# Pacing the indirect row transfers of four routed expert stages by counters of the work beside them

## The chip, the cores and the metric

The kernel runs on one core of a Trainium2 chip. The metric is device time in microseconds (us) from start to end of one launch. Three runs of the kernel before took 1173.87, 1173.54 and 1167.33 us; their median is 1173.54 us.

## The reference

The input is 8 sequences of 256 tokens, 128 features each, 2048 tokens in all. Six residual blocks follow one another:

```python
x = x + 0.5 * _L0_ffn_ref(_layernorm(x), ...)    # 8 experts, best 2, swiglu
x = x + _L0_attn_ref(_layernorm(x), ...)         # 8 heads, each query keeps its 25 best keys
x = x + 0.5 * _L0_ffn_ref(_layernorm(x), ...)    # the same weights again
x = x + 0.5 * _L1_ffn_ref(_layernorm(x), ...)    # 8 experts, best 2, relu
x = x + _L1_attn_ref(_layernorm(x), ...)         # 16 heads against 256 fixed source rows
x = x + 0.5 * _L1_ffn_ref(_layernorm(x), ...)
```

In each of the four expert blocks a gate picks two of eight experts for every token and weighs their two outputs by a softmax.

## The kernel before

**Tiling.** The 2048 tokens are 16 tiles of 128 rows, in four chunks of four tiles. Each expert block is worked in two parts. One chunk goes through all eight experts whatever its gate says ("dense": D0 to D3, one per expert block). The other three chunks, 12 tiles, are sorted by expert ("sorted": S0 to S3).

**A sorted stage.** The normalized rows of 12 tiles lie in the SBUF buffer `xnS`. VectorE works out, for each token and each of its two experts, a row number in a DRAM table `xs` (`posu`, L1275, in `dve_place`). GpSimd then writes each tile's rows there twice, once per expert, with two indirect DMAs of 64 KB (`pool_scatter`, L1840): 24 transfers for 12 tiles. SyncE loads the table back in 19 blocks of 256 rows (`load_x_block`, L1975), and TensorE transposes each block (L363), runs the two layers (L375, L388), and VectorE adds a bias into `ysb` (L1334), which ScalarE stores to a DRAM table `ys` (L902). When all of `ys` is stored, GpSimd fetches each tile's two result rows back with two indirect DMAs (`pool_gather`, L1852), 24 again, into `yg`, which has room for 8 tiles. VectorE adds them to `x` (`dve_combine`, L1352 and L1357).

**Order.** Every engine's program is one list written out by hand; an engine never passes an instruction of its own list that waits. The order is S0, first attention with its 64 steps, D1's gate work, S1, D1, the value projections of the second attention (`pe_a1_VT`, `pe_a1_VO`), D2, S2, 32 "pairs" of heads of the second attention, S3, D3. So these indirect transfers lie beside other work:

- the gather of S1 beside D1 (`pe_dense`; its first-layer steps j are L332 and count `F["h"]`, its second-layer steps are L344);
- the scatter of S2 beside the four value steps (L635, counted by `C["VO"]`) and D2;
- the gather of S2 beside the first pairs (L661 scores, L677 product with the values in four steps u of a pair, counted by `C["PV"]`);
- the scatter of S3 beside the last four pairs, 28 to 31, from the moment `posu` of S3 is known;
- the gather of S3 beside D3.

In the kernel before GpSimd sends each of these 24 back to back, once the first may go. In the gathers the first transfer of each tile waits in addition for the room in `yg` (`M["x"]`). Between them GpSimd's list holds small pieces for other engines: variances to the power of minus one half (`pool_rstd` L1825 and L1827, `pool_a1_rstd` L1884 and L1886), a copy of the normalized rows (`pool_a1_keep`, L1897, which the pair 8 needs first), and the closing normalization of a chunk (`pool_a1_end`, L1901 to L1916).

**What waits for the transfers.** SyncE's list of a sorted stage sends the weight loads of the first six blocks (L1970), then waits until all 24 scatters have landed, then loads the first six row blocks:

```python
for n in range(NBLK):
    load_w(e, g.k, g.w0 + n, ...)
    if n == XSLOTS - 1:
        e.wait_ge(s_sc, 16 * 2 * GT * (g.i + 1))
        for k in range(XSLOTS):
            load_x_block(e, g, k)
```

`load_w` itself waits until the weight buffer's last user is done: for the sixth block of S2 that is expert 5 of D2. VectorE waits for gathered tiles at fixed places: S1's tiles 0 to 3, 4 to 7 and 8 to 11 at its steps j = 5, 8 and 12 of D1; S2's at pairs 2, 6 and 7; S3's one per step from step 5 of D3 on.

Of the kernel before, what the change touches and what calls it, by code (L numbers as in the profile page):

```python
# [16 lines left out]
CT = 4  # L17
CN = CT * P
NC = NT // CT
E = 8  # L20
# [8 lines left out]
GT = 3 * CT  # L29
# [27 lines left out]
def build(nc, packed, packed_b, x_in, out):  # L57
    ctx = ExitStack()
    with ctx:
        def sb(name, cols, dt=F32, rows=P):  # L60
            return ctx.enter_context(nc.sbuf_tensor(name, [rows, cols], dt))
# [4 lines left out]
        def sems(stage, names):  # L66
            return {n: sem(f"{stage}_{n}") for n in names.split()}

        def after(e, s, n):

            if n > 0:
                e.wait_ge(s, n)
# [8 lines left out]
        def cst(name, a=0, b=None, rows=slice(0, P)):  # L81
# [58 lines left out]
        VO = sb("VO", H1 * 2 * W1)  # L140
# [48 lines left out]
        F = sems("all", "comb cT cTe b2 b2x h ev vc hb y x")  # L189
# [4 lines left out]
        C = sems("a1", "stats mv veps rstd xn T xT q rr mn ex eq sq ss ln rs qn S e PV den acc "  # L194
                       "stats2 mv2 end x bv bve VT VTe VO VOe VOo keep")
# [52 lines left out]
        S1 = Sorted(1, [Part(4, 1, 0, 0, 1, 1), Part(5, 1, 1, 1, 1, 1), Part(6, 1, 2, 2, 0)], E + NBLK)  # L248
        D1 = Dense(1, Part(7, 1, 3, 3, 0, 0, False), E + 2 * NBLK)
        D2 = Dense(2, Part(11, 2, 3, 3, 1, 1), 2 * E + 2 * NBLK)  # L250
        S2 = Sorted(2, [Part(8, 2, 0, 0, 0), Part(9, 2, 1, 1, 0), Part(10, 2, 2, 2, 0)], 3 * E + 2 * NBLK)
        S3 = Sorted(3, [Part(12 + n, 3, ORDER[n], n, 7, 7, False) for n in range(3)], 3 * E + 3 * NBLK, 7)
        D3 = Dense(3, Part(15, 3, ORDER[3], 3, 0, 0, False), 3 * E + 4 * NBLK)
# [315 lines left out]
        PAIRS = FB * NC  # L569
# [1251 lines left out]
        def pool_rstd(e, m):  # L1821
            r, q1 = rstdM[m.q % 4], m.q + 1
            e.wait_ge(R["mv"], q1)
            after(e, R["xn"], m.q - 3)
            e.tensor_scalar(r[:, CT:], mvM[m.q % 4][:, 1:2 * CT:2], LN_EPS, None, ALU.add).then_inc(R["veps"], 1)  # L1825
            e.wait_ge(R["veps"], q1)
            e.tensor_tensor(r[:, 0:CT], r[:, CT:], mhalf[:, :], ALU.pow).then_inc(R["rstd"], 1)  # L1827

        def at(g, t, k):

            return bass.IndirectOffsetOnAxis(ap=posu[g.p][:, k * GT + t:k * GT + t + 1], axis=0)

        def pool_scatter(e, g, lo=0, hi=2 * GT):

            if lo == 0:
                e.wait_ge(M["posu"], g.i + 1)
                after(e, M["bT"], NBLK * g.i)
            for i in range(lo, hi):
                t, k = i // 2, i % 2
                e.indirect_dma_start(xs[:, :], at(g, t, k), xnS[:, g.tile(t)], None).then_inc(s_sc, 16)  # L1840

        def pool_gather(e, g, lo=0, hi=2 * GT):

            if lo == 0:
                for n in range(YSLOTS):
                    e.wait_ge(s_ys[n], 16 * ((g.first + NBLK + YSLOTS - 1 - n) // YSLOTS))
            for i in range(lo, hi):
                t, k = i // 2, i % 2
                if k == 0:
                    after(e, M["x"], GT * g.i + max(t - GY + 1, 0))  # L1850
                y = (t % GY * 2 + k) * D
                e.indirect_dma_start(yg[:, y:y + D], None, ys[:, :], at(g, t, k)).then_inc(s_g[t % GY], 16)  # L1852

        def pool_a0_rstd(e, b):
            e.wait_ge(A["mv"], b + 1)
            e.tensor_scalar(rstd[:, CT:CT + 2], mv[:, 1:4:2], LN_EPS, None, ALU.add).then_inc(A["veps"], 1)
            e.wait_ge(A["veps"], b + 1)
            e.tensor_tensor(rstd[:, 0:2], rstd[:, CT:CT + 2], mhalf[:, 0:2], ALU.pow).then_inc(A["rstd"], 1)
# [7 lines left out]
        def pool_a0(e):  # L1866
            for a in range(8 * B):
                b, r = a // 8, a % 8
                if b + 1 < B and r == 0:
                    pool_a0_rstd(e, b + 1)  # L1870
                if a in NORM_A0:
                    pool_rstd(e, S1.parts[NORM_A0[a]])
                pool_a0_negm(e, a)
                if a < 8 * B - 1:
                    any_select(e, a)
                if a < GT:
                    pool_gather(e, S0, 2 * a, 2 * a + 2)
                if a > RANK_A0:
                    n = a - RANK_A0 - 1
                    pool_scatter(e, S1, n, n + 1)  # L1880

        def pool_a1_rstd(e, c):
            e.wait_ge(C["mv"], c + 1)
            e.tensor_scalar(rstd[:, CT:2 * CT], mv[:, 1:2 * CT:2], LN_EPS, None, ALU.add).then_inc(C["veps"], 1)  # L1884
            e.wait_ge(C["veps"], c + 1)
            e.tensor_tensor(rstd[:, 0:CT], rstd[:, CT:2 * CT], mhalf[:, 0:CT], ALU.pow).then_inc(C["rstd"], 1)  # L1886
# [7 lines left out]
        def pool_a1_keep(e, c):  # L1894
            e.wait_ge(C["xn"], c + 1)
            after(e, C["x"], c - 1)
            e.tensor_tensor(rows4(zacc[c % 2][:, :]), rows4(xn[:, :]), row("a1_bo"), ALU.add).then_inc(C["keep"], 1)  # L1897

        def pool_a1_end(e, c):
            e.wait_ge(C["mv2"], c + 1)  # L1900
            e.tensor_scalar(rstd2[:, CT:2 * CT], mv2[:, 1:2 * CT:2], LN_EPS2, None, ALU.add).then_inc(C["end"], 1)  # L1901
            e.wait_ge(C["end"], 5 * c + 1)
            e.tensor_tensor(rstd2[:, 0:CT], rstd2[:, CT:2 * CT], mhalf[:, 0:CT], ALU.pow).then_inc(C["end"], 1)
            e.wait_ge(C["end"], 5 * c + 2)
            z = zacc[c % 2]
            for t in range(CT):
                i = e.tensor_scalar(z[:, t * P:t * P + P], z[:, t * P:t * P + P], mv2[:, 2 * t:2 * t + 1], rstd2[:, t:t + 1],
                                    ALU.subtract, ALU.mult)
            i.then_inc(C["end"], 1)
            e.wait_ge(C["end"], 5 * c + 3)  # L1910
            e.tensor_tensor(rows4(z[:, :]), rows4(z[:, :]), row("a1_g"), ALU.mult).then_inc(C["end"], 1)
            e.wait_ge(C["end"], 5 * c + 4)
            e.tensor_tensor(rows4(z[:, :]), rows4(z[:, :]), row("a1_b"), ALU.add).then_inc(C["end"], 1)
            e.wait_ge(C["end"], 5 * c + 5)
            to = x[:, chunk(ORDER[c])]
            e.tensor_tensor(to, to, z[:, :], ALU.add).then_inc(C["x"], 1)  # L1916

        def gpsimd_program(e):

            e.memset(qn[:, 0:NBLK * BS // 2], 0.0).then_inc(s_zero, 1)  # L1920
            e.wait_ge(s_mhalf, 1)
            for m in [D0.m] + S0.parts:
                pool_rstd(e, m)
            e.wait_ge(s_fill, 32)
            pool_scatter(e, S0)
            pool_a0_rstd(e, 0)
            pool_a0(e)
            pool_scatter(e, S1, 8 * B - RANK_A0 - 1, 4 * CT)
            pool_rstd(e, D1.m)
            pool_scatter(e, S1, 4 * CT)  # L1930
            pool_gather(e, S1, 0, 3 * CT)
            pool_rstd(e, S2.parts[0])
            pool_gather(e, S1, 3 * CT, 5 * CT)
            pool_rstd(e, S2.parts[1])
            pool_gather(e, S1, 5 * CT)
            pool_rstd(e, S2.parts[2])
            pool_rstd(e, D2.m)
            pool_scatter(e, S2)
            pool_a1_rstd(e, 0)
            pool_a1_keep(e, 0)  # L1940
            pool_gather(e, S2, 0, 4 * CT)
            pool_a1_rstd(e, 1)
            pool_gather(e, S2, 4 * CT)
            pool_a1_keep(e, 1)
            for c in range(NC - 1):
                pool_a1_end(e, c)
                pool_rstd(e, S3.parts[c])
                if c + 2 < NC:
                    pool_a1_rstd(e, c + 2)
                    pool_a1_keep(e, c + 2)  # L1950
            pool_scatter(e, S3)
            pool_a1_end(e, NC - 1)
            pool_rstd(e, D3.m)
            pool_gather(e, S3)


        block = ctx.enter_context(nc.Block())
# [104 lines left out]
        @block.gpsimd  # L2062
        def _(e):
            gpsimd_program(e)
# [98 lines left out]
```

## Time and profile before

| what | value |
|---|---|
| runs of the kernel before | 1173.87, 1173.54, 1167.33 us (median 1173.54) |
| the profiled execution | 1167.31 us, its span 1165.5 us |
| granted TensorE clock, mean | 0.784 of full |
| busy share of PE, DVE, ACT, POOL | 88%, 69%, 45%, 41% |
| indirect scatters | 96, 96.1 us of GpSimd, 1001 ns each |
| indirect gathers | 96, 95.5 us of GpSimd, 994 ns each |

PE is TensorE, PEld its weight loads, DVE VectorE, ACT ScalarE, POOL GpSimd, SP SyncE (SPq its queue). The span runs from the first to the last instruction. Busy shares are averages over stages with different limits. Lines such as L1840 are those of the kernel before. An indirect DMA's time on POOL is the time in which its descriptors are made; the data land later.

### The profile page before, as it was taken

How to read it: one execution, taken by the hardware profiler on the slowest of the kernel's cores; microseconds unless marked ns; L12 is line 12 of the kernel's file. 1: busy time of each engine (PE TensorE's matmuls, PEld its weight loads, DVE VectorE, ACT ScalarE, POOL GpSimd, SP SyncE). 2: the span in 40 equal slices, each digit the busy share in tenths (PEclk: the TensorE clock that was granted, in tenths of full speed). 3: DMA queues.
4: the chain of work that ended last, by engine and by line, in shares of the span. 5: the costliest groups of instructions: out<-in, count | busy, mean ns of one | idle time of the engine just before them, and what ended most of it. 6: DMA issues, size and time to landing. Idle time of an engine off the chain costs nothing.

```text
span 1165.5 us, 17608 instructions
## 1 busy us (share of the span) xinstructions
PE 1028.1 (88%) x5074; PEld 779.7 (67%) x5074; DVE 808.1 (69%) x3081; ACT 524.5 (45%) x1098; POOL 478.9 (41%) x546
## 2 busy tenths in 40 slices
PE   5949969899999998986799886998999999885994
PEld 3628947677777776765598464795666666554973
DVE  5734599999999898988545585325678786764324
ACT  3316633434334333322576431457566566552541
POOL 2260068855556545556600635303504030317125
PEclk9979955555555555555699896999999999998999
DMA  9436417300000000003268320481100000013762
GB/s 310 138 110 193 155 28 204 41 1 1 0 1 1 1 1 0 1 1 110 68 194 238 118 74 32 135 245 51 37 1 1 1 1 1 1 42 105 221 186 70
DMA packets 59423, 90.90 MB, mean 78 GB/s; under 512 B 11056, under 2 KB 40896, under 8 KB 58944
## 3 DMA queue, kind: packets, MB, share of 16 engines
q1 hardware_dynamic: 42240, 67.22, 20.1%
q0 software_dynamic: 6144, 12.60, 3.8%
q10 hardware_dynamic: 10944, 9.97, 2.5%
q8 instruction: 42, 0.69, 0.2%
q14 instruction: 53, 0.43, 0.1%
HBM read 69.93 MB, written 26.11 MB: 82 GB/s over the span
## 4 chain that ended last, share of the span: by engine, by line
PE 44%; issue 11%; POOL 11%; DVE 10%; ACT 2%; DMA 1%; POOLq 0%; DVEq 0%; ACTq 0%
PE bank L677 9%; PE bank L375 6%; PE bank L388 4%; POOL vb L1510 4%; PE bank L661 4%; PE bank L455 3%; POOL hb L1516 3%; PE bank L478 3%; POOL yg L1852 3%; PE bank L643 2%; PE bank L651 2%; PE bank L464 2%; PE bank L332 2%; PE bank L344 2%; PE bank L363 1%
## 5 line engine op out<-in xcount | busy, mean ns | idle before, releaser
L1510 POOL TENSOR_SCALAR vb<-sS,m8s 128x256 f32<-128x256 f32 x126 | 115.9, 931 | 124.4 <-DVE m8s L1469 124.4
L1852 POOL DMA_INDIRECT yg<-ys,posu x96 | 95.5, 994 | 148.7 <-DMA ys<-ysb 122.5
L1469 DVE MAX8 m8s<-sg 128x8 f32<-128x256 f32 x384 | 142.4, 412 | 0.0
L1840 POOL DMA_INDIRECT xs<-xnS,posu x96 | 96.1, 1001 | 84.4 <-DVE posu L1275 56.8
L958 ACT ACTIVATE hb<-sS,negm 128x256 f32<-128x256 f32 x128 | 58.0, 501 | 160.1 <-POOL negm L1864 160.1
L455 PE MATMUL bank<-zacc,exb 16*128 16x256 f32 x256 | 128.0, 661 | 1.2 <-ACT sS L951 0.7
L375 PE MATMUL bank<-xbT,ws 128*128 128x256 f32 x456 | 117.1, 395 | 0.0
L478 PEld LDWEIGHTS bank<-kn,qn 128*128 128x128 f32 x512 | 117.0, 334 | 0.0
L478 PE MATMUL bank<-kn,qn 128*128 128x17 f32 x512 | 110.6, 358 | 0.0
L464 PE MATMUL bank<-pk,hb 128*128 128x128 f32 x256 | 71.4, 435 | 37.3 <-POOL hb L1516 36.3
L1477 DVE MATCH_REPLACE8 sg<-m8s,sg 128x256 f32<-128x256 f32 x256 | 102.6, 407 | 0.0
L464 PEld LDWEIGHTS bank<-pk,hb 128*128 128x128 f32 x256 | 45.8, 216 | 78.8 <-POOL hb L1516 57.0
L332 PE MATMUL bank<-xnT,ws 128*128 128x512 f32 x192 | 96.8, 640 | 1.2 <-ACT VO L1063 0.9
L375 PEld LDWEIGHTS bank<-xbT,ws 128*128 128x128 f32 x456 | 85.1, 200 | 9.5 <-issue 0.5
L455 PEld LDWEIGHTS bank<-zacc,exb 16*128 16x128 f32 x256 | 72.1, 315 | 27.3 <-issue 11.1
L388 PEld LDWEIGHTS bank<-ws,hbM 128*128 128x128 f32 x608 | 79.3, 192 | 6.3 <-issue 1.7
L344 PEld LDWEIGHTS bank<-ws,hb 128*128 128x128 f32 x512 | 63.5, 197 | 28.6 <-issue 20.5
L1516 POOL TENSOR_TENSOR hb<-vb,hb 128x512 f32<-128x512 f32 x63 | 79.9, 1268 | 5.2
L1640 DVE SCALAR_TENSOR_TENSOR zacc<-bank,rden,zacc 128x128 f32<-128x128 f32 x256 | 78.0, 347 | 5.1
L388 PE MATMUL bank<-ws,hbM 128*128 128x128 f32 x608 | 79.7, 275 | 0.8 <-DVE ysb L1334 0.8
L344 PE MATMUL bank<-ws,hb 128*128 128x128 f32 x512 | 64.7, 282 | 12.5 <-DVE x L1307 12.5
L1334 DVE TENSOR_TENSOR ysb<-bank,ws 128x256 f32<-128x256 f32 x76 | 31.7, 421 | 63.3 <-PE bank L388 63.3
(201 smaller groups left out, 1936.8 us busy)
## 6 DMA issues: line engine op xcount, KB each, us to landing
ws<-tab_m SPq DMA_DIRECT2D x46, 450.0 KB, 3.7
ws<-tab_m SPq DMA_DIRECT2D x54, 321.0 KB, 3.8
xb<-xs SPq DMA_DIRECT2D x76, 128.0 KB, 3.7
ys<-ysb ACTq DMA_DIRECT2D x76, 128.0 KB, 3.7
pk<-packed SPq DMA_DIRECT2D x1, 3209.0 KB
tab_m<-packed SPq DMA_DIRECT2D x5, 512.0 KB, 11.8
xs<-qn SPq DMA_DIRECT2D x2, 1216.0 KB, 9.7
ws<-packed SPq DMA_DIRECT2D x8, 256.0 KB, 4.4
```

What stands on the lines that cost most here:

```text
L332: i = e.matmul(u.hid(j, s)[:, :], w[:, f:f + P], xnT[:, chunk(u.c)], start=True, stop=True)
L344: i = e.matmul(bank[2 + x_ % 2][:, t * P:t * P + P], hbD[:, (2 * x_ + a) % 4 * CN + t * P:(2 * x_ + a) % 4 * CN + t * P + P], ws[(u.w0 + x ...
L375: i = e.matmul(g.hid(b, s, a), w[:, f:f + P], xbT[b % 2][:, :], start=True, stop=True)
L388: i = e.matmul(bank[2 + b % 2][:, t * P:t * P + P], hbM[:, half(b)][:, a * BS + t * P:a * BS + t * P + P], ws[(g.w0 + n) % SLOTS][:, w + a ...
L455: i = e.matmul(bank[4 + a % 2][:, n * S:n * S + S], qT[p][r, n * S + qt * P:n * S + qt * P + P], kT[p][r, n * S:n * S + S], start=True, st ...
L464: i = e.transpose(bank[6 + a % 2][:, n * P:n * P + P], pS[:, q:q + P], cst("ident"))
L478: i = e.matmul(bank[2 + g][:, h * W:h * W + W], pT[:, q:q + P], V0[p][:, (t * H0 + h) * W:(t * H0 + h + 1) * W], start=t == 0, stop=t == 1)
L677: i = e.matmul(bank[n % 2][:, j * W1:j * W1 + W1], AT[g % 2][:, a:a + P], VO[:, (2 * h + t) * W1:(2 * h + t + 1) * W1], start=t == 0, stop ...
L1469: e.max(m8s[:, m:m + 8], s).then_inc(A["tk"], 1)
L1510: i = e.tensor_scalar(msk[:, n * S:n * S + S], sS[:, s:s + S], m[:, n, TOPK - 1:TOPK], None, ALU.is_ge)
L1516: e.tensor_tensor(pS[:, q], msk[:, :], eS[:, q], ALU.mult).then_inc(A["p"], 1)
L1852: e.indirect_dma_start(yg[:, y:y + D], None, ys[:, :], at(g, t, k)).then_inc(s_g[t % GY], 16)
```

## The change

Each scatter and gather may now be given a function `beat`, called ahead of a tile's first transfer, which makes GpSimd wait for a count of the work beside it. Five stretches get one: the gather of S1 (`beat_d1`), the scatter of S2 (`beat_values`), the gather of S2 (`beat_first_pairs`), the scatter of S3 (`beat_last_pairs`), the gather of S3 (`beat_d3`). The first attention's stretches (S0, and the scatter of S1) stay as they were. In the gather of S2 the piece `pool_a1_rstd(e, 1)` moves from behind tile 7 to behind tile 3. No transfer, size or buffer changes. (`after(e, s, n)` is a wait for n that is left out where n is 0; `PAIRS` is 32, `E` is 8; `D1.j0`, `D2.j0`, `D3.j0` are the counts of first-layer steps ahead of these stages.)

```diff
-        def pool_scatter(e, g, lo=0, hi=2 * GT):
+        def pool_scatter(e, g, lo=0, hi=2 * GT, beat=None):
...
             for i in range(lo, hi):
                 t, k = i // 2, i % 2
+                if beat and k == 0:
+                    beat(e, t)
                 e.indirect_dma_start(xs[:, :], at(g, t, k), xnS[:, g.tile(t)], None).then_inc(s_sc, 16)
...
-        def pool_gather(e, g, lo=0, hi=2 * GT):
+        def pool_gather(e, g, lo=0, hi=2 * GT, beat=None):
...
                 if k == 0:
                     after(e, M["x"], GT * g.i + max(t - GY + 1, 0))
+                    if beat:
+                        beat(e, t)
...
+        def beat_d1(e, t):
+            e.wait_ge(F["h"], D1.j0 + t + 1)
+
+        def beat_values(e, t):
+            if 2 <= t < 5:
+                e.wait_ge(C["VO"], t)
+            elif t >= 5:
+                e.wait_ge(F["h"], D2.j0 + 2 * t - 9)
+
+        def beat_first_pairs(e, t):
+            after(e, C["PV"], 2 * t)
+
+        def beat_last_pairs(e, t):
+            if t < 6:
+                e.wait_ge(C["PV"], 4 * PAIRS - 14 + 2 * t)
+
+        def beat_d3(e, t):
+            e.wait_ge(F["h"], D3.j0 + min(t + 4, 2 * E))
...
-            pool_gather(e, S1, 0, 3 * CT)
+            pool_gather(e, S1, 0, 3 * CT, beat_d1)
             pool_rstd(e, S2.parts[0])
-            pool_gather(e, S1, 3 * CT, 5 * CT)
+            pool_gather(e, S1, 3 * CT, 5 * CT, beat_d1)
             pool_rstd(e, S2.parts[1])
-            pool_gather(e, S1, 5 * CT)
+            pool_gather(e, S1, 5 * CT, beat=beat_d1)
...
-            pool_scatter(e, S2)
+            pool_scatter(e, S2, beat=beat_values)
             pool_a1_rstd(e, 0)
             pool_a1_keep(e, 0)
-            pool_gather(e, S2, 0, 4 * CT)
+            pool_gather(e, S2, 0, 2 * CT, beat_first_pairs)
             pool_a1_rstd(e, 1)
-            pool_gather(e, S2, 4 * CT)
+            pool_gather(e, S2, 2 * CT, beat=beat_first_pairs)
...
-            pool_scatter(e, S3)
+            pool_scatter(e, S3, beat=beat_last_pairs)
             pool_a1_end(e, NC - 1)
             pool_rstd(e, D3.m)
-            pool_gather(e, S3)
+            pool_gather(e, S3, beat=beat_d3)
```

## Rows read from the trace of the kernel before

**Rows 1.** Timeline of PE, pair 30 and S3's first block: start, us, engine, line, count [idle before].
```profile
1057.22 4.18 PE L677 MATMUL bank<-VO,hb 128*128 128x129 f32 x32
...
1076.59 0.66 PE L363 MATMUL bank<-pk,xb 128*128 128x128 f32 x2 [10.93 <-issue]
```
**Rows 2.** Timeline of POOL, scatter of S3: the fifth and the last of its 24.
```profile
1048.09 0.96 POOL L1840 DMA_INDIRECT xs<-xnS,posu  x1 [0.30 <-issue]
...
1072.07 0.96 POOL L1840 DMA_INDIRECT xs<-xnS,posu  x1 [0.30 <-issue]
```
**Rows 3.** Timeline of SP at S3's start; waits of SP's queue: total us, times, longest.
```profile
1074.33 2.70 SPq L1975 DMA_DIRECT2D xb<-xs  x6
...
SPq L1975 <- DMA xs<-xnS,posu: 24.5, 1, 24.5
```
**Rows 4.** Timelines of POOL (last scatter of S2), PE and SP, D2 into S2.
```profile
739.39 0.96 POOL L1840 DMA_INDIRECT xs<-xnS,posu  x1 [0.31 <-issue]
...
746.21 1.88 PE L332 MATMUL bank<-xnT,ws 128*128 128x512 f32 x4
...
755.00 0.38 PE L363 MATMUL bank<-pk,xb 128*128 128x128 f32 x2
...
730.84 19.56 SPq L1970 DMA_DIRECT2D ws<-tab_m  x6
750.49 2.74 SPq L1975 DMA_DIRECT2D xb<-xs  x6
```
**Rows 5.** Timelines of PE, DVE and POOL, pairs 1 to 8; chain: one gather's landing.
```profile
816.61 4.18 PE L677 MATMUL bank<-VO,sS 128*128 128x129 f32 x32
...
824.45 1.13 DVE L1352 SCALAR_TENSOR_TENSOR x<-yg,pw,x 128x128 f32<-128x128 f32 x4
...
828.05 0.23 POOL L1884 TENSOR_SCALAR rstd<-mv 128x4 f32<-128x4 f32 x1 [3.74 <-DVE mv L1584]
...
851.94 4.18 PE L677 MATMUL bank<-VO,sS 128*128 128x129 f32 x32
...
877.63 0.61 DVE L1640 SCALAR_TENSOR_TENSOR zacc<-bank,rden,zacc 128x128 f32<-128x128 f32 x2
...
1155.27 2.59 DMA yg<-ys,posu
```
**Rows 6.** Timelines of PE and POOL, D1 and the gather of S1's tile 10.
```profile
671.44 3.68 PE L332 MATMUL bank<-xnT,ws 128*128 128x512 f32 x8
...
674.90 1.08 POOL L1852 DMA_INDIRECT yg<-ys,posu  x1 [0.19 <-issue]
```
**Rows 7.** Timelines of PE and POOL, D3 and the gather of S3's tile 0.
```profile
1121.10 2.74 PE L332 MATMUL bank<-xnT,ws 128*128 128x512 f32 x6
...
1126.42 1.08 POOL L1852 DMA_INDIRECT yg<-ys,posu  x1 [33.12 <-DMA ys<-ysb]
```
**Rows 8.** Timeline of POOL, first attention: instructions behind three and two waits.
```profile
381.54 1.87 POOL L1510 TENSOR_SCALAR vb<-sS,m8s 128x256 f32<-128x256 f32 x2 [3.53 <-DVE m8s L1469]
383.49 1.27 POOL L1516 TENSOR_TENSOR hb<-vb,hb 128x512 f32<-128x512 f32 x1
384.73 0.22 POOL L1864 TENSOR_SCALAR negm<-m8s 128x2 f32<-128x2 f32 x1
```
**Rows 9.** Windows: busy us of PE, PEld, DVE, ACT, POOL; PEclk, DMA share, GB/s.
```profile
1065.60:1076.50 10.90, 0.07 (x1) 0.00 (x0) 2.06 (x12) 0.00 (x0) 8.95 (x11) 0.63 0.21 67
...
1080.00:1082.00 2.00, 2.00 (x7) 1.65 (x6) 0.00 (x0) 1.11 (x3) 1.66 (x2) 0.50 0.88 243
1082.00:1084.00 2.00, 2.00 (x14) 1.79 (x13) 0.00 (x0) 1.11 (x3) 0.00 (x0) 0.96 0.27 98
```
**Rows 10.** Page, part 5 (busy us, mean ns | idle before); line L1293 (min/median/max ns).
```profile
L1852 POOL DMA_INDIRECT yg<-ys,posu x96 | 95.5, 994 | 148.7 <-DMA ys<-ysb 122.5
L1840 POOL DMA_INDIRECT xs<-xnS,posu x96 | 96.1, 1001 | 84.4 <-DVE posu L1275 56.8
...
L1293 DVE TENSOR_SCALAR vbM<-vbM x32: 393/426/684, 20.1 to 690.7; 128x512 f32<-128x512 f32 x32
```

## The prediction

> **What bounds the kernel now.** I read the timelines of the five places where an indirect transfer gets a wait, since a wait can cost or save only where the transfer, or what is queued behind it, ends last. Each place needs two looks: when GpSimd sent the tile before, and when the counter that is now waited for reaches its value. Where the counter is first, the wait passes at once; where it is later, the transfer moves, and the question is what lay between the transfer's end and its user.
>
> The one stage boundary that a paced transfer holds up is the start of S3. TensorE ends the last pair, then stands idle for 10.93 us until the first row block [rows 1]. In that time GpSimd is still sending scatters, the last at 1072.07 [rows 2]; SyncE, which must see all 24 landed, stands in one wait of 24.5 us for them and sends the row loads at 1074.33, 2.26 us behind the last scatter's start [rows 3]. TensorE's first transpose at 1076.59 is another 2.26 us behind that. At the start of S2 it is the other way round: the last scatter goes out at 739.39, but SyncE is held by a weight load until 750.4 and sends the row loads at 750.49, and TensorE takes the first block at 755.00, straight behind D2 [rows 4]. There the scatter has some 9 us to spare.
>
> **The change, part by part.**
>
> *Scatter of S3: +6.2 us, on the path.* Tiles 0 to 5 wait for 114, 116, ... 124 finished value steps of 128, four to a pair. 122, for tile 4, is the second step of pair 30 (counted from 0). That pair's products start at 1057.22 and take 4.18 us [rows 1], so half of them are done at 1059.3. From tile 4's first transfer, 16 are left. Their spacing is (1072.07 - 1048.09) / 19 = 1.26 us [rows 2], so the last starts at 1059.3 + 15 x 1.26 = 1078.2, in place of 1072.07. Tile 5 needs 124, the end of pair 30 at 1061.4, and would go at 1061.8 anyway; tiles 6 to 11 have no wait. So the end of the scatter moves by 6.2 us, and with it the whole chain to S3's first transpose. Nothing covers it, since in that gap TensorE and ScalarE already do nothing and VectorE works 2.06 of 10.9 us [rows 9]. Behind the scatter on GpSimd's list stands the closing normalization of the last chunk, which VectorE wants for D3's statistics beside block 4 of S3; it moves by the same 6.2 us as that block. The bounds: 0 if the six counters were early, 6.2 by this count; I take 6.2, since both ends of the sum are rows of the same stretch.
>
> A second cost could hang on this one: TensorE now idles some 17 us instead of 10.93. Its granted clock had fallen within the shorter gap (0.63 over it), is 0.50, 1.2 of 2.4 GHz, until 1082, and 0.96 in the next two microseconds [rows 9]. It can't fall below the level that it already reached, so I add 0.
>
> *Scatter of S2: 0.* Tile 11 now waits for 13 first-layer steps of D2. Step 12 is the first half of the row at 746.21 [rows 4], done at 747.15; the second transfer of that tile starts at 748.4, 9 us later than before. By the 2.26 us above, SyncE would be let go at 750.7, against 750.49, and the first transpose could start at 752.9. TensorE gets there at 755.00. The cover is 2 us; each microsecond beyond it would be S2's. Behind the scatter on GpSimd stands a small power (`pool_a1_rstd`), whose input VectorE makes only beside block 1 of S2.
>
> *Gather of S2 and the moved power: 0.* Tile 3 waits for 6 value steps, the second step of pair 1: the row at 816.61, half done at 818.7 [rows 5]. Its second transfer starts at 820.0 and lands 2.59 us later, at 822.6; VectorE takes tiles 0 to 3 at 824.45. Cover 1.8 us. The power that moved from behind tile 7 to behind tile 3 waited 3.74 us for VectorE before and starts when it did, at 828.05, so that tiles 4 to 11 follow it. The last of them waits for 22 value steps, the middle of the row at 851.94, and is out by some 856; VectorE wants it beside pair 7, and the copy queued behind it is first wanted ahead of 877.63 [rows 5], some 20 us later.
>
> *Gathers of S1 and S3: 0.* In both, the counters are ahead. The tightest of S1 is tile 10: its step is the first half of the row at 671.44, done at 673.3, and it went out at 674.90 [rows 6]. Of S3 it is tile 0: four steps are done by 1123.8, it went out at 1126.42, held by the stores of S3 [rows 7]; later tiles have more room, since a tile takes GpSimd 2.5 us (two transfers) and D3's two steps per expert are shorter than two tiles.
>
> *The waits themselves: 0 (0 to 1.6 us).* No row has an indirect transfer behind a second wait that has already passed. The nearest rows are GpSimd's in the first attention: L1516 with three waits starts 0.08 us behind the instruction before it, L1864 with two starts with no gap [rows 8]. 20 such waits lie on a path (12 in S3's gather, whose pace ends the kernel, and 8 in S1's first two groups): 0 to 20 x 0.08 = 1.6. I take 0, the row with two waits, and keep 1.6 for the range. No row prices a gain beside that, except the one that follows.
>
> *Neighbours' contention: 0 (-4.5 to 0).* An undisturbed issue takes 0.96 us; the means are 0.994 and 1.001 [rows 2, 10]. So the gathers lose 96 x 0.034 and the scatters 96 x 0.041, 7.2 us in all, the 120 paced of the 192 about 4.5, and if all of it vanished and all lay on the path, 4.5 would be the gain. In the other direction the clamp of D1, on VectorE, has a median of 426 ns over D0 and D1, with transfers beside it in D1 alone [rows 10]. I take 0: a stretch beside the same work has no other neighbours for being paced. The Trainium skill, page "SBUF — State Buffer", section "SBUF: two separate sides", says that VectorE's two-port operations and GpSimd lock each other out of a shared port, and that descriptor making starves meanwhile. By that rule the change could give back at most the same 4.5 us, and the sum would come to +1.7, 1175.2 us on the median's scale; the rows show a loss of some 4% per issue [rows 10], not a starved queue.
>
> The sum is +6.2 us. The profiled execution took 1167.31 us, 6.2 us below the median of the three runs and with the lowest of them, so on its scale the result is 1173.5. On the median's, 1173.54 + 6.2 = 1179.7. That is what I predict, 0.5% slower.
>
> **Rivals.**
>
> *It comes out even (about 1173.5).* Either the waits of S3's scatter pass earlier than I count, and nothing moves, or most of the 4.5 us of contention comes back and meets the 6.2. For it: the counters of the other places were all early, so the one that isn't stands out. Against: the count of 122 and the row of pair 30 leave little to interpret.
>
> *Clearly slower (about 1186).* The scatter of S2 runs past its cover. Place: SyncE's wait ahead of S2's row loads. If the last transfer starts later than 750.4 (748.4 plus 2), TensorE idles at S2's start as it does at S3's; with the clock at half for about 5.4 us as there [rows 1, 9], 2.7 us are lost on top. It takes a slip of 3 us past that point to pass 1% together with the 6.2. For it: nine of that scatter's tiles wait. Against: the cover (SyncE's weight load, TensorE's arrival) hangs on the same steps of D2 as the last tile's wait, so what delays one delays the other.
>
> *Clearly faster (about 1160).* Paced transfers would let the work beside them run faster by 20 us. It needs more than four times the 4.5 us that the issue times show as lost; TensorE's pairs beside the last scatters have no such slack.
>
> **How the numbers follow.** About 1%, 11.7 us, is what a measurement of this kernel can tell from no change, seeing that three runs spread over 6.5 us. I give the forecast 0.73, the even case 0.12, the slower one 0.11, the faster one 0.04. 6.2 us is within 1%; by the spread of the runs and the 1.6 us of waits I move 0.06 of the forecast to slower. Faster by over 1%: 0.04; within 1%: 0.73 - 0.06 + 0.12 = 0.79; slower: 0.17. The range goes from the even case less half the spread, 1170, to the slower one and the 1.6 us of waits, 1188.
>
> **What would show it.** In the changed kernel's trace: the last scatter of S3 starts about 21 us behind the start of pair 30's products (1078.2 - 1057.2; 14.9 before), TensorE's idle time ahead of S3 is about 17 us; S2's first transpose still follows D2 with no gap; the gathers of S1 and S3 keep their spacing of about 1.25 us per transfer; GpSimd's issues keep their means. It would be wrong if that idle time stayed at 11 us, or if S2 began behind a gap.

## The result and the profile after

The changed kernel took 1176.89 us (median of 12 runs, 1174.02 to 1180.81) against 1169.16 us for the kernel before (12 runs, 1165.14 to 1173.87). The ratio is 1.0067, with a 95% interval of 1.0048 to 1.0085: 7.8 us slower (5.6 to 9.9). The profiled execution took 1173.40 us, and its span of 1171.6 us is 6.1 us more than the span before.

GpSimd's timeline, changed kernel: four transfers of S2's scatter and gather, then S3's scatter, then S3's gather (start, us, engine, line, idle before and its releaser).

```profile
747.06 0.96 POOL L1843 DMA_INDIRECT xs<-xnS,posu  x1 [1.29 <-PE bank L332]
748.32 0.95 POOL L1843 DMA_INDIRECT xs<-xnS,posu  x1 [0.30 <-issue]
...
818.97 0.94 POOL L1857 DMA_INDIRECT yg<-ys,posu  x1 [2.85 <-PE bank L677]
820.22 0.95 POOL L1857 DMA_INDIRECT yg<-ys,posu  x1 [0.30 <-issue]
...
827.60 0.23 POOL L1889 TENSOR_SCALAR rstd<-mv 128x4 f32<-128x4 f32 x1 [6.44 <-DVE mv L1584]
...
1046.76 1.14 POOL L1843 DMA_INDIRECT xs<-xnS,posu  x1 [28.30 <-PE bank L677]
...
1053.09 0.96 POOL L1843 DMA_INDIRECT xs<-xnS,posu  x1 [1.33 <-PE bank L677]
...
1059.12 0.95 POOL L1843 DMA_INDIRECT xs<-xnS,posu  x1 [1.30 <-PE bank L677]
...
1078.06 0.96 POOL L1843 DMA_INDIRECT xs<-xnS,posu  x1 [0.30 <-issue]
...
1132.50 1.08 POOL L1857 DMA_INDIRECT yg<-ys,posu  x1 [33.10 <-DMA ys<-ysb]
...
1136.40 0.95 POOL L1857 DMA_INDIRECT yg<-ys,posu  x1 [0.30 <-PE bank L332]
...
1161.37 0.94 POOL L1857 DMA_INDIRECT yg<-ys,posu  x1 [0.30 <-issue]
```

The releaser tells where a wait held something back: tiles 0, 2 and 4 of S3's scatter were let go by TensorE's value steps (L677). Tile 4 went at 1059.12 and the last of the 24 at 1078.06, against 1072.07 [rows 2]. In S3's gather TensorE is named too (1136.40), but there the idle time is the usual 0.30 us: nothing was held back.

TensorE's timeline at the starts of S2 and S3, changed kernel.

```profile
754.55 0.38 PE L363 MATMUL bank<-pk,xb 128*128 128x128 f32 x2
...
1082.33 0.66 PE L363 MATMUL bank<-pk,xb 128*128 128x128 f32 x2 [17.09 <-issue]
```

SyncE's timeline at the same two places: its row loads.

```profile
750.55 2.82 SPq L2001 DMA_DIRECT2D xb<-xs  x6
...
1080.31 2.70 SPq L2001 DMA_DIRECT2D xb<-xs  x6
```

TensorE's first second-layer product of S3, before and in the changed kernel.

```profile
1083.23 1.05 PE L388 MATMUL bank<-ws,hbM 128*128 128x128 f32 x8
```

```profile
1089.32 1.05 PE L388 MATMUL bank<-ws,hbM 128*128 128x128 f32 x8
```

The chain is the one of before, moved: last scatter 1078.06, row loads 2.25 us later, first transpose 2.02 us after that. The profile names no releaser for TensorE's idle time ("issue"); in the program TensorE waits there for the row block's load, and the experiments below move the last transfer and the idle time together. The idle time grew from 10.93 [rows 1] to 17.09 us, by 6.16 us. The first second-layer product came 6.09 us later than before, and the span is 6.1 us longer. The two figures differ a little because TensorE ended the last pair some 0.4 us earlier in this execution and took 0.35 us more from the first transpose to that product. At S2 there is still no idle time ahead of the first transpose, although the scatter ended 9 us later than before [rows 4].

VectorE's timeline (taking S2's tiles 0 to 3) and the page's groups of indirect transfers (busy us, mean ns | idle before), changed kernel.

```profile
824.00 1.13 DVE L1352 SCALAR_TENSOR_TENSOR x<-yg,pw,x 128x128 f32<-128x128 f32 x4
```

```profile
L1857 POOL DMA_INDIRECT yg<-ys,posu x96 | 95.3, 993 | 164.6 <-PE bank L332 72.1
...
L1843 POOL DMA_INDIRECT xs<-xnS,posu x96 | 95.4, 994 | 100.5 <-DVE posu L1275 33.0
```

VectorE took the tiles without a wait. The mean issue times are 993 and 994 ns against 994 and 1001 [rows 10]: together 0.9 us less over 192 transfers.

### The profile page after: what moved, and what is told of

Read it like the earlier page. It is cut to its first block, busy times and chain, and to the rows that moved or that the text cites. A ratio compares the mean times of both kernels' runs of the same rounds, so it can differ in the third digit from the quotient of the medians.

```text
span 1171.6 us, 17643 instructions
## 1 busy us (share of the span) xinstructions
PE 1029.6 (88%) x5074; PEld 779.0 (66%) x5074; DVE 809.8 (69%) x3081; ACT 524.8 (45%) x1098; POOL 477.5 (41%) x546
## 4 chain that ended last, share of the span: by engine, by line
PE 45%; issue 12%; DVE 10%; POOL 9%; ACT 3%; DMA 1%; POOLq 0%; DVEq 0%; ACTq 0%
PE bank L677 9%; PE bank L375 6%; PE bank L388 4%; POOL vb L1510 4%; PE bank L661 4%; PE bank L455 3%; POOL hb L1516 3%; PE bank L478 3%; PE bank L332 3%; PE bank L643 2%; PE bank L344 2%; PE bank L651 2%; PE bank L464 2%; POOL yg L1857 1%; PE bank L363 1%
```

## The experiments

All times below are differences to the kernel before in the same call, from the ratio of the runs with its interval. The idle time is TensorE's ahead of S3, 10.93 us before.

| kernel | idle time ahead of S3, us | time, us |
|---|---|---|
| changed kernel | 17.09 | +7.8 (5.6 to 9.9) |
| waits of S3's scatter alone | 17.22 | +8.0 (5.5 to 10.3) |
| all but those | 10.85 | -0.4 (-2.0 to +1.3) |
| six waits there, four steps earlier | 11.19 | -0.2 (-1.9 to +1.4) |
| four waits there, eight steps later | 28.02 | +16.4 (13.0 to 19.8) |
| four of S3's scatters left out | 5.63 | -5.5 (-7.5 to -3.5) |
| S2's scatter alone, later | 10.76 | +5.5 (3.5 to 7.4) |

**S3's scatter alone.** The kernel before, with the waits of one of the five stretches.

```diff
-            pool_scatter(e, S3)
+            pool_scatter(e, S3, beat=beat_last_pairs)   # PV >= 114 + 2 t, t < 6
```

> The kernel before with the waits of S3's scatter alone. Theory (the end of S3's scatter holds S3's start, nothing else of the change costs): last scatter about 6 us later, TensorE's idle time ahead of S3 about 17 us in place of 10.9, +6.2 us. Rival 1 (the cost is spread over all five stretches' waits): under +3 us. Rival 2 (the longer idle time also costs clock, the 7.7 us of the runs against 6.1 of the traces): +7 to +9 us.

TensorE's timeline at S3's start in this kernel:

```profile
1084.63 0.66 PE L363 MATMUL bank<-pk,xb 128*128 128x128 f32 x2 [17.22 <-issue]
```

The ratio is 1.0068 (1.0047 to 1.0088), as in the changed kernel (1.0067). The waits of this one stretch make the whole difference. The idle time is the theory's; the time of the runs holds both 6.2 and the upper rival's 7 to 9, so the runs alone don't tell these two apart.

**All but S3's scatter.** The changed kernel, with those waits taken out.

```diff
-            pool_scatter(e, S3, beat=beat_last_pairs)
+            pool_scatter(e, S3)
```

> The changed kernel with S3's scatter sent back to back again, the other four stretches paced. Theory: 0 against the kernel before (-0.5 to +0.5); S3's scatter ends at about 1072 us and TensorE idles about 11 us ahead of S3. Rival 1 (the waits cost by themselves): +1.5 to +5 us. Rival 3 (paced transfers relieve the work beside them): faster by 2 us or more.

TensorE's timeline at S3's start in this kernel:

```profile
1082.82 0.66 PE L363 MATMUL bank<-pk,xb 128*128 128x128 f32 x2 [10.85 <-issue]
```

The ratio is 0.9997 (0.9983 to 1.0011). Four stretches with 45 waits neither cost nor gain; a cost of 1.5 us or more lies outside the interval, a gain of 2 us at its edge.

**Waits at the same place, earlier and later.** The kernel before, with waits in S3's scatter at other counts, six in the earlier kernel and four in the later one.

```diff
 earlier:  e.wait_ge(C["PV"], 4 * PAIRS - 18 + 2 * t)   # t < 6: 110 to 120
 later:    e.wait_ge(C["PV"], 4 * PAIRS - 6 + 2 * t)    # t < 4: 122 to 128
```

> The kernel before with six waits at S3's scatter, each for four value steps fewer (110, 112, ... 120). The steps are done before the tiles would go, but for tile 4 by about 0.1 us. Theory: +0.2 us (0 to 0.5), the same number of waits at no cost. Rival 1 (a wait costs by itself, or pacing does): +1 to +6 us.

> The kernel before with waits at tiles 0 to 3 of S3's scatter for eight value steps more than in the change (122 to 128). Tile 0 goes at 1059.4 us, the last transfer starts 23 x 1.26 us later, at 1088.5, 16.4 us later than before. Theory, one for one: +16.4 us, TensorE idle about 27 us. Rival 2 (a longer idle time costs clock on top): +18 us or more, with the half clock lasting longer than 6 us into S3.

TensorE's timeline at S3's start, first in the earlier, then in the later kernel:

```profile
1077.75 0.66 PE L363 MATMUL bank<-pk,xb 128*128 128x128 f32 x2 [11.19 <-issue]
```

```profile
1095.73 0.66 PE L363 MATMUL bank<-pk,xb 128*128 128x128 f32 x2 [28.02 <-issue]
```

Six waits cost nothing that the runs can tell (0.9998, 0.9984 to 1.0012) where the counter is ahead or, at tile 4, 0.4 us behind; four cost 16.4 us (1.014, 1.0111 to 1.0169) where it lags. The idle time is longer by 0.26 and by 17.09 us, against 6.16 in the change. The price is how late the last transfer goes, not how many waits there are.

The windows of the later kernel (busy us of PE, PEld, DVE, ACT and POOL, granted clock, DMA share, GB/s) and of the changed one answer the question of the clock.

```profile
1067.70:1095.70 28.00, 0.01 (x1) 0.00 (x1) 2.03 (x11) 0.00 (x0) 21.94 (x25) 0.55 0.18 58
...
1097.70:1099.70 2.00, 2.00 (x7) 1.53 (x7) 0.00 (x0) 0.68 (x2) 1.90 (x2) 0.50 0.77 216
1099.70:1101.70 2.00, 2.00 (x9) 1.51 (x8) 0.00 (x0) 1.01 (x4) 1.27 (x1) 0.61 0.80 211
1101.70:1103.70 2.00, 2.00 (x16) 1.90 (x15) 0.26 (x1) 1.08 (x4) 0.00 (x0) 1.00 0.09 33
```

```profile
1065.20:1081.50 16.30, 0.04 (x1) 0.00 (x0) 2.03 (x11) 0.00 (x0) 12.75 (x15) 0.59 0.15 51
...
1085.00:1087.00 2.00, 2.00 (x8) 1.53 (x7) 0.00 (x0) 1.04 (x3) 1.84 (x3) 0.50 0.80 222
1087.00:1089.00 2.00, 2.00 (x8) 1.62 (x7) 0.00 (x0) 0.98 (x4) 0.74 (x1) 0.59 0.61 211
1089.00:1091.00 2.00, 2.00 (x16) 1.90 (x15) 0.42 (x1) 0.73 (x3) 0.00 (x0) 1.00 0.01 2
```

After 28 us of idle time the full clock is back within the slice that ends 6.0 us behind the first transpose, after 17 within the one that ends 6.7 us behind it, after 10.93 it is 0.96 in the slice that begins 5.4 us behind it [rows 9]. What the half clock costs there can be read from the way between the first transpose and the first second-layer product: 6.64 us before, 6.99 in the changed kernel, 6.62 behind the 28 us (and 6.04 behind the 5.63 us of the next experiment). Behind 28 us no more is lost than behind 10.93, so the rival that charges the length of a longer gap to the clock falls; in the change it is 0.35 us at most.

**Four of S3's scatters left out.** The kernel before; the rows of two tiles are not written, and SyncE waits for 20 transfers.

```diff
-            pool_scatter(e, S3)
+            pool_scatter(e, S3, 0, 2 * GT - 4)
...
-        e.wait_ge(s_sc, 16 * 2 * GT * (g.i + 1))
+        e.wait_ge(s_sc, 16 * 2 * GT * (g.i + 1) - (64 if g is S3 else 0))
```

> The kernel before with the last four of S3's 24 scatters left out (two tiles' rows are not written, and SyncE waits for 20). Theory: the kernel before was itself held there, one for one: the scatter ends 4 x 1.26 = 5.0 us earlier, TensorE idles about 5.9 us ahead of S3, -5.0 us. Rival (something else, the weight loads or the last chunk's closing, is next in line within the gap): -1 to -3 us.

TensorE's timeline, then GpSimd's (the last scatter), in this kernel:

```profile
1075.17 0.66 PE L363 MATMUL bank<-pk,xb 128*128 128x128 f32 x2 [5.63 <-issue]
```

```profile
1070.90 0.96 POOL L1840 DMA_INDIRECT xs<-xnS,posu  x1 [0.30 <-issue]
```

This execution came to the last pairs some 3.9 us later than the profile of before, so its points in time can't be set against that one's, but its distances can. The idle time shrinks by 5.30 us and the ratio is 0.9953 (0.9936 to 0.997), -5.5 us against the -5.0 expected; the first transpose follows the last scatter by 4.27 us, as in the changed kernel. So the kernel before was already held by the end of this scatter, and it is one for one in both directions.

**S2's scatter, later.** The kernel before, with the waits of S2's scatter alone, those on D2 set four steps later (three for the last tile).

```diff
+            elif t >= 5:
+                e.wait_ge(F["h"], D2.j0 + min(2 * t - 5, 2 * E))
...
-            pool_scatter(e, S2)
+            pool_scatter(e, S2, beat=beat_values)
```

> The kernel before with the waits of S2's scatter alone, those on D2 four steps later than in the change (tile 10 waits for 15 of 16 steps, tile 11 for 16). The last transfer starts at about 754.5 us, SyncE is let go at 756.8, the first transpose could start at 759.0 in place of 755.0. Theory (2 us of cover in the change, then one for one): a gap ahead of S2 of about 4 us, +4.0 us, and up to 2.7 more if TensorE's clock falls in that gap. Rival (S2's start isn't bound by the scatter at all, as SyncE's row loads run ahead): 0 to +1 us.

Timelines of GpSimd (last scatter), SyncE (row loads) and TensorE (first transpose), then the windows and the first second-layer product of S2, in this kernel:

```profile
754.44 0.96 POOL L1842 DMA_INDIRECT xs<-xnS,posu  x1 [0.30 <-issue]
```

```profile
756.68 2.70 SPq L1983 DMA_DIRECT2D xb<-xs  x6
```

```profile
758.68 0.69 PE L363 MATMUL bank<-pk,xb 128*128 128x128 f32 x2 [3.88 <-DMA xb<-xs]
```

```profile
754.80:758.60 3.80, 0.01 (x1) 0.00 (x0) 1.13 (x4) 0.00 (x0) 0.60 (x1) 0.88 0.28 85
...
760.60:762.60 2.00, 2.00 (x7) 1.53 (x7) 0.00 (x0) 0.64 (x2) 0.00 (x0) 0.50 0.75 217
...
764.60:766.60 2.00, 2.00 (x17) 1.90 (x16) 0.05 (x1) 0.99 (x3) 0.00 (x0) 1.00 0.08 26
```

```profile
765.46 1.05 PE L388 MATMUL bank<-ws,hbM 128*128 128x128 f32 x8
```

The same in the kernel before: a window, and that product.

```profile
761.00:763.00 2.00, 2.00 (x16) 1.90 (x15) 1.61 (x10) 1.14 (x4) 0.48 (x2) 1.00 0.27 43
```

```profile
759.63 1.05 PE L388 MATMUL bank<-ws,hbM 128*128 128x128 f32 x8
```

Every step came within 0.4 us of its place: 754.44 for 754.5, 756.68 for 756.8, 758.68 for 759.0, an idle time of 3.88 us for 4. Six microseconds more delay than the change's 748.32 gave 3.88 us of idle time: 2.2 us of cover. The granted clock, 1.00 from 755 to 763 us in the kernel before, was 0.50 behind the gap and 1.00 again by some 764.6. The first transpose came 3.68 us later than before, the first second-layer product 5.83 us: 2.15 us were lost in between, at half clock. The time of the runs is +5.5 us (1.0047, 1.003 to 1.0063); its interval alone doesn't tell 3.88 from 5.8, the trace does. So an opened boundary at S2 costs the gap and a stretch at half clock, as the slower rival of the prediction had it (2.7 us there). It only didn't open in the change.

## Why the prediction was right, step by step

**The scatter of S3, +6.2 us: right.** Tile 4 went at 1059.12 (forecast: half of pair 30 done at 1059.3), the last transfer at 1078.06 (1078.2). The chain of waits of the changed kernel has pair 30's products:

```profile
1056.86 1.99 PE bank L677 x16
```

The last scatter started 21.2 us behind that (forecast 21, before 14.9). TensorE's idle time grew by 6.16 us. The step was shown from four sides: with this wait alone, without it alone, with it moved both ways, and with fewer transfers.

**The clock behind the longer gap, 0: right to a few tenths.** The way from the first transpose to the first second-layer product took 0.35 us more than before, and 0.02 us less behind the 28 us of the later kernel.

**The scatter of S2, 0 with 2 us of cover: right.** SyncE's row loads went at 750.55 (forecast 750.7), the first transpose had no idle time ahead of it, and the late version measured the cover at 2.2 us. Ten of this scatter's tiles wait, not the nine that the prediction's rival counts; nothing hangs on it.

**The gather of S2 and the moved power, 0: right.** Tile 3's second transfer went at 820.22 (forecast 820.0), VectorE took the four tiles at 824.00 without a wait, and the power at 827.60 still waited for VectorE's variances, 6.44 us now. It started no earlier for having been moved ahead of four tiles: 0.45 us ahead of before, as was S2's first transpose.

**The gathers of S1 and S3, 0, and the waits themselves, 0: right.** S3's gather takes 28.87 us from first to last start, against 28.85 [rows 5, 7]: twelve waits that have passed cost nothing that the trace shows. S1's takes 33.03 us, against 32.85. The kernel with all but S3's scatter bounds all of these together at -2.0 to +1.3 us.

**Contention, 0: right.** The issue times fell by 0.9 us in all, and the kernel with all but S3's scatter shows no gain. The prediction's 4.5 us takes 0.96 us as the undisturbed issue for both kinds; the gathers' own is 0.94, which makes it some 5.6 us; 0.9 us of that came back. The Trainium skill, page "SBUF — State Buffer", section "SBUF: two separate sides", describes an exclusion between VectorE's two-port operations and GpSimd. If it is at work here, it comes to a few per cent of an issue's time on average (993 and 994 ns against 0.94 to 0.96 us), paced or not; no run here separates it from other causes.

**The level, 1179.7 against 1176.89 us.** The difference that was forecast held; the base didn't. The three runs of the kernel before had a median of 1173.54 us, the twelve one of 1169.16. The base was 4.4 us too high and the difference 1.6 us below that of the runs, so that the level came within 2.8 us is in part luck.

**What stays open.** The runs give 7.8 and 8.0 us where the traces give 6.2 of idle time, 6.5 with the 0.35 us behind the first transpose. Each interval holds both, so it may be the spread of the runs, but the two agree, and taken together their intervals come to some 6.3 to 9.5 us (an estimate), with the traces at the lower end. The clock's return behind a longer gap doesn't explain more, since behind 28 us no more was lost. Where the rest would come from is not shown.

**No version beats both.** The change without S3's wait is the kernel before within the interval. Leaving transfers out showed where time could be won, at the length of S3's scatter, but no way to shorten it with all rows written was run.

## What to carry to other kernels

A wait that paces a transfer is free as long as the counter is ahead of the transfer's own pace, and costs one for one from the point where the last transfer's end passes its cover; so set the counts from two timelines, when the transfer would go and when the count is reached, and add the time of the transfers still to be sent behind the last wait. Look first for a stage boundary that already stands idle for that very transfer: there is no cover at all, and a later start is paid in full. Where a boundary opens anew, add what the clock's fall costs behind it, some 2 us at S2 here.

## What the runs showed of the hardware that was not expected

The spread of the runs, several microseconds for one kernel, is in part the clock's. The changed kernel and the one with all but S3's scatter have the same program up to the last pairs, and yet the same TensorE work, from D1's last steps to the start of D2, took 32.7 us in one profiled execution and 37.0 in the other. Windows of the changed kernel, then of the other:

```profile
690.00:722.70 32.70, 20.68 (x168) 17.76 (x166) 21.24 (x112) 3.91 (x8) 9.80 (x11) 0.75 0.13 37
```

```profile
692.00:729.00 37.00, 26.41 (x169) 22.36 (x169) 21.62 (x112) 3.91 (x8) 9.74 (x11) 0.60 0.11 33
```

The granted clock is 0.75 in one and 0.60 in the other, and TensorE is busy 5.7 us longer for 169 matmuls against 168. It is a stretch with many short gaps on TensorE. The 23 runs of the kernel before that stand beside the first experiments point the same way: they lie between 1165.47 us, with a mean granted clock of 0.785, and 1173.74 us, with 0.776. One profile can't tell an effect of this size from a change; the idle time ahead of one stage could, to a few tenths of a microsecond.
